# A fused attention and mixture-of-experts kernel: token tiles of four heads by four batches, and x added on VectorE in place of an identity matmul and a ScalarE copy

**Trace summary.** The page is one execution under the profiler, slowest core; times in us unless marked ns, Lnnn a source line. Parts: engine busy times, 40 slices in busy tenths (PEclk is TensorE's granted clock), DMA queues, the critical chain, the costliest instruction groups (busy, mean ns, idle before and its releaser), DMA issues.

```text
span 163.8 us, 2752 instructions
## 1 busy us (share of the span) xinstructions
PE 131.6 (80%) x733; PEld 95.1 (58%) x734; DVE 98.7 (60%) x251; ACT 67.8 (41%) x154; POOL 101.4 (62%) x97
## 2 busy tenths in 40 slices
PE   3977999999999999701769999999999999990000
PEld 1264575654545779601317889888898888870000
DVE  0879796697988965898472444344444544420364
ACT  3079760145514430519301455555565555540000
POOL 7109699959999994009476447777777774254000
PEclk9999999999999999995585999999999999999555
DMA  4949721598555600006024213332332432111895
GB/s 144 347 115 217 246 64 36 153 275 279 158 175 181 189 7 0 0 0 224 34 66 102 79 47 93 111 120 81 111 96 96 109 95 84 64 58 74 223 348 198
DMA packets 17945, 20.88 MB, mean 127 GB/s; under 512 B 2096, under 2 KB 16464, under 8 KB 17936
## 3 DMA queue, kind: packets, MB, share of 16 engines
q1 hardware_dynamic: 10464, 9.96, 20.2%
q0 software_dynamic: 2208, 6.03, 11.8%
q10 hardware_dynamic: 5264, 4.77, 9.3%
HBM read 15.62 MB, written 5.14 MB: 127 GB/s over the span
## 4 chain that ended last, share of the span: by engine, by line
PE 69%; DMA 10%; DVE 10%; POOL 5%; issue 2%; SPq 1%; ACT 1%; ACTq 1%; POOLq 0%; DVEq 0%
PE Z L826 7%; PE Z L828 7%; PE Z L827 7%; PE x_banks L932 7%; PE x_banks L931 7%; PE x_banks L930 7%; DMA wr_sb<-in_L_ffn_Wr 4%; PE Z L930 3%; PE x_banks L944 3%; PE Z L931 3%; PE Z L932 3%; DMA oT<-choice_rows 3%; POOL kx L406 3%; PE Z L965 3%; PE x_banks L870 3%; PE Z L834 2%
## 5 line engine op out<-in xcount | busy, mean ns | idle before, releaser
L429 POOL DMA_INDIRECT choice_rows<-terms,dst_row x23 | 22.6, 984 | 14.4 <-ACT terms L529 9.5
L411 POOL DMA_INDIRECT terms<-xn_rows,src_tok x23 | 22.6, 985 | 10.2 <-PE x_banks L944 5.6
L391 POOL TENSOR_TENSOR w_lo<-raw_q,w_hi 128x1536 fp32r<-128x1536 f32 x8 | 27.5, 3450 | 1.1 <-ACT w_hi L458 1.1
L554 DVE TENSOR_TENSOR terms<-Z,qx 128x640 f32<-128x640 f32 (+1 forms) x32 | 20.5, 690 | 7.6 <-PE Z L828 7.6
L554 DVE TENSOR_TENSOR C<-x_banks,C 128x256 f32<-128x256 f32 x23 | 9.8, 424 | 19.3 <-ACT C L515 19.3
L930 PE MATMUL x_banks<-w_hi,xh 128*128 x46 | 20.1, 437 | 0.0
L557 DVE TENSOR_REDUCE oT<-terms 128x128 f32<-128x1024 f32 x16 | 19.3, 1208 | 0.0
L932 PE MATMUL x_banks<-w_hi,xl 128*128 x46 | 18.6, 404 | 0.0
L931 PE MATMUL x_banks<-w_lo,xh 128*128 x46 | 18.4, 401 | 0.0
L554 DVE TENSOR_TENSOR xl<-x_banks,xh 128x256 fp32r<-128x256 f32 x23 | 9.7, 424 | 14.0 <-ACT xh L509 14.0
L515 ACT ACTIVATE C<-x_banks 128x256 f32<-128x256 f32 x23 | 8.8, 384 | 19.6 <-PE x_banks L932 19.6
(11 more groups left out here) (157 smaller groups left out, 275.3 us busy)
## 6 DMA issues: line engine op xcount, KB each, us to landing
toep<-kpad SPq DMA_DIRECT2D x16, 128.0 KB, 3.2
raw_q<-in_L_ffn_Wg ACTq DMA_DIRECT2D x6, 256.0 KB, 3.3
raw_q<-in_L_ffn_Wu ACTq DMA_DIRECT2D x6, 256.0 KB, 4.1
raw_q<-in_L_ffn_Wd ACTq DMA_DIRECT2D x6, 256.0 KB, 4.2
X<-in_x SPq DMA_DIRECT2D x2, 512.0 KB, 4.4
C<-in_ctx SPq DMA_DIRECT2D x2, 512.0 KB, 6.5
xn_rows<-raw_q SPq DMA_DIRECT2D x3, 256.0 KB, 2.4
C<-choice_rows SPq DMA_DIRECT2D x3, 256.0 KB, 4.0
```

The costliest lines, as they stand in the source:

```text
L391: nc.gpsimd.tensor_tensor(w_lo[:, e, :], w_raw[:, s, :], w_hi_f[:, e, :], ALU.subtract).then_inc(s_lo, 1)
L411: pool.indirect_dma_start(rows[:, k % 4, :], None, xn_d, bass.IndirectOffsetOnAxis(ap=src_tok[:, k:k + 1], axis=0)).then_inc(s_gath[k % 4] ...
L429: pool.indirect_dma_start(y_d, bass.IndirectOffsetOnAxis(ap=dst_row[:, n:n + 1], axis=0), ys[:, n % 4, :], None).then_inc(s_scat[n % 4], 16)
L554: return nc.vector.tensor_tensor(dst, a, b, op)
```

**Starting point.**

| what | us |
|---|---|
| median of 3 runs (lowest 165.58, highest 169.85) | 165.67 |
| the profiled execution's own time | 165.65 |
| its span in the profile | 163.8 |
| PE busy | 131.6 |
| DVE busy | 98.7 |
| ACT busy | 67.8 |
| POOL busy | 101.4 |
| first convolution starts | 15.16 |
| logits start on DVE | 65.13 |
| first transpose of a gathered block | 85.97 |
| last scatter issued | 148.42 |

**Task.**

```python
def _L0_xattn_ref(k, v, q, ssm_kernel, D, head_dim):
    kv = jnp.einsum('bhil,bhjl->bijhl', k_, v_)          # products of the 8 channels of a head
    y = causal convolution of kv with ssm_kernel along l  # by rfft and irfft of twice the length
    out = y + kv * D[None, None, None, :, None]
    out = jnp.einsum('bijhl,bhil->bjhl', out, q_)
    return out as (B, H * head_dim, L)

def _L0_ffn_ref(x, Wr, Wg, Wu, Wd):                       # 8 experts, 2 chosen for each token
    probs = softmax(x @ Wr); topk_w, topk_idx = top_k(probs, 2); topk_w /= sum(topk_w)
    for i in range(8):
        output += w_i * ((silu(x @ Wg[i]) * (x @ Wu[i])) @ Wd[i])   # w_i is 0 where i wasn't chosen

x = x + _L0_xattn_ref(ctx, ctx, _layernorm(x), ssm_kernel, D, 8)
x = x + _L0_ffn_ref(_layernorm(x), Wr, Wg, Wu, Wd)
```

**Patch.** A tile of tokens becomes four heads (32 channels) by four batches, so that the four pairs of tiles complete one after another. ctx, x and q are transposed by pair, most of them between the convolutions, into two rings of four heads (`kx`, `qx`). After heads 4, 8 and 12 the attention of that pair is transposed back, in matmuls whose right side (`fw`) holds the flip and the router's weights side by side, so that one matmul gives both the attention and its part of the logits. The identity matmul that put x into PSUM, and ScalarE's copy of the sum, give way to one VectorE addition of x and the attention from PSUM (`add_x`). Logits, choice of experts, statistics and the normalisation of a pair are done beside the next heads (`beside`). Further, VectorE alone builds all of `at_row`, in bf16, and TensorE takes them up one by one; slot numbers are split by a large-number rounding in place of integers; `src_tok` is summed directly as an integer; the loads of expert weights move to SyncE's queue; and the last loads, sums and stores go by four pairs, stores on two queues. The diff, cut to its core:

```diff
     NT = K * B
-    HALF = B // 2
+    HB = B // 2
+    NG = 4
+    HG = H // NG
...
-    out_t = out.rearrange("b p l -> p b l")
+    def tile_rows(dram, n):
+
+        half, heads = n % 2 * HB, n // 2 * HG * G
+        return dram[half:half + HB, heads:heads + HG * G, :].rearrange("b c l -> c b l")
...
+        qT = Q[:].rearrange("p b l -> p (b l)").rearrange("p (g q c) -> p g q c", g=NG, q=2 * LT)
...
+        X1_bank = [TA, TA, TA, TB]
+        X1_ps = [T[:, :, E:E + L] for T in X1_bank]
+        o_route_ps = [[T[:, :, 0:E], T[:, :, E + L:2 * CW]] for T in X1_bank]
+        q_route_ps = [T[:, :, 2 * CW:2 * CW + E] for T in X1_bank]
+        rank_ps = TA[:, 0, 0:(B + 1) * E].rearrange("p (b e) -> p b e", e=E)
+        index_ps = Z1[:, 0, 0:2 * NBLK].rearrange("p (n k) -> p n k", n=2)
...
         def _(sp):
-            for sems, dst, src in ((s_x, X, x_t), (s_ctx, C, ctx_t)):
-                for i in range(2):
-                    half = slice(i * HALF, (i + 1) * HALF)
-                    sp.dma_start(dst[:, half, :], src[:, half, :]).then_inc(sems[i], 16)
+            for g in range(NG):
+                for sems, dst, src in ((s_x, X, x), (s_ctx, C, ctx)):
+                    for n in (2 * g, 2 * g + 1):
+                        sp.dma_start(dst[:, n, :], tile_rows(src, n)).then_inc(sems[g], 16)
...
-            pool.wait_ge(s_kT, 4)
+            split_after = {5: 0, 7: 1, 9: 2, 11: 3, 13: 4, 15: 5}
+            pool.wait_ge(s_kT, 1)
             for h in range(1, H):
                 if h >= 4:
                     pool.wait_ge(s_conv, h - 3)
+                if h % HG == 0:
+                    pool.wait_ge(s_kT, h // HG + 1)
                 products(nc.gpsimd, h, h % 4).then_inc(s_kv, 1)
...
-            pool.wait_ge(s_row, 1)
-            for n in range(ROW_DVE, NT):
-                nc.gpsimd.tensor_scalar(at_row[:, n, :], iota_r[:], row_i[:, n:n + 1], None,
-                                        ALU.is_equal).then_inc(s_row1, 1)
...
+            def take_root(n):
+                act.wait_ge(s_var, n + 1)
+                nc.scalar.activation(root[:, roots[n]], var[n // 2 and 1][:, roots[n]], ACT.Sqrt).then_inc(s_root, 1)
+
+            def evacuate_k(g):
+                act.wait_ge(s_ctr, g + 1)
+                if g >= 2:
+                    act.wait_ge(s_kv, HG * (g - 1) - 1)
+                evacuate(nc.scalar.copy, kx[:, g % 2], TB[:, 0, :], 0).then_inc(s_kT, 1)
+
+            def evacuate_q(g):
+                act.wait_ge(s_qtr, g + 1)
+                if g >= 2:
+                    act.wait_ge(s_qkv, HG * (g - 1))
+                evacuate(nc.scalar.copy, qx[:, g % 2], TB[:, 1, :], LEAD).then_inc(s_qx, 1)
+                nc.scalar.copy(qT[:, g], TB[:, 1, :].rearrange("p (q c) -> p q c", c=P)).then_inc(s_qT, 1)
+
+            def normalise(n, tiles):
+                act.wait_ge(s_shift, n + 1)
+                for b in range(tiles.start, tiles.stop):
+                    nc.scalar.activation(Q[:, b, :], X[:, b, :], ACT.Identity, bias=shift[:, b:b + 1],
+                                         scale=rstd[1][:, b:b + 1]).then_inc(s_xn, 1)
...
-            for c in range(B // 2):
-                act.wait_ge(s_back, c + 1)
-                nc.scalar.copy(X[:, 2 * c:2 * c + 2, :], X1_ps[c // 2][:, c % 2 * 2:c % 2 * 2 + 2, :]).then_inc(s_kept, 1)
-            act.wait_ge(s_var, 2)
-            nc.scalar.activation(root[:], var[1][:], ACT.Sqrt).then_inc(s_root, 1)
-            act.wait_ge(s_lo, E)
-            act.wait_ge(s_shift, 1)
-            for b in range(XN_ACT):
-                nc.scalar.activation(Q[:, b, :], X1_ps[b // HALF][:, b % HALF, :], ACT.Identity, bias=shift[:, b:b + 1],
-                                     scale=rstd[1][:, b:b + 1]).then_inc(s_xn, 1)
...
+            wrap(8, 9)
+            split_hi(2)
+            wrap(10)
+            evacuate_k(3)
+            wrap(11)
+            split_hi(3)
+            evacuate_q(3)
+            wrap(12, 13)
+            split_hi(4)
+            wrap(14)
+            take_root(2)
+            wrap(15)
+            split_hi(5)
+            normalise(0, slice(0, 4))
+            split_hi(6)
+            take_root(3)
+            normalise(1, PAIR[2])
+            split_hi(7)
+            take_root(4)
+            normalise(2, PAIR[3])
...
+                n = statistics(PAIR[g])
+            dve.wait_ge(s_kT, 1)
+            first = mark(products(nc.vector, 0, 0))
+            settle(n)
+            n = aggregate(slice(2, B), 0)
+            settle(first)
+            wrap_products(nc.vector.tensor_copy, 0).then_inc(s_kv0, 1)
+            settle(n)
+            variance(slice(2, B), 0)
+            for n in reciprocal_root(slice(2, B), 0, 1):
+                settle(n)
+            step(tt(std[:], var[0][:], rstd[0][:], ALU.mult))
+            query(PAIR[1])
...
                 dve.wait_ge(s_qkv, h + 1)
...
-            def heads(numbers):
-
-                for h in numbers:
-                    weighted(h)
-                    if h:
-                        summed(h - 1)
...
+                g, hl = h // HG, h % HG
+                total(oT[:, g, :, :].rearrange("p q (j b) -> p q b j", b=HB)[:, :, :, hl * G:(hl + 1) * G],
+                      terms[:, h % 3].rearrange("p (q b) (j r) -> p q b j r", b=HB, j=G)).then_inc(s_head, 1)
+
+            def query_logits(g):
+                dve.wait_ge(s_route, g + 2)
+                tt(q_logits[:, PAIR[g], :], q_route_ps[g], std[:, PAIR[g]].unsqueeze(2).to_broadcast([P, 2, E]),
+                   ALU.mult).then_inc(s_qlog, 1)
+
+            def group_logits(g):
+                dve.wait_ge(s_back, g + 1)
+                dve.wait_ge(s_qlog, g + 1)
+                step(tt(logits[:, PAIR[g], :], o_route_ps[g][0], q_logits[:, PAIR[g], :], ALU.add))
+                tt(logits[:, PAIR[g], :], o_route_ps[g][1], logits[:, PAIR[g], :], ALU.add).then_inc(s_logit, 1)
+                dve.wait_ge(s_logit, g + 1)
+                for b in (2 * g, 2 * g + 1):
+                    last = nc.vector.max(top[:, b, :], logits[:, b, :])
+                return mark(last)
+
+            def group_members(g):
+                for b in (2 * g, 2 * g + 1):
+                    last = nc.vector.max_index(top_e[:, b, :], top[:, b, :], logits[:, b, :])
+                step(last)
+                step(tt(chosen[:, :, PAIR[g], :], iota_e[:, PAIR[g], :].unsqueeze(1).to_broadcast([P, K, 2, E]),
+                        top_e[:, PAIR[g], 0:K].rearrange("p b k -> p k b").unsqueeze(3).to_broadcast([P, K, 2, E]),
+                        ALU.is_equal))
+                tt(member[:, PAIR[g], :], chosen[:, 0, PAIR[g]], chosen[:, 1, PAIR[g]], ALU.add).then_inc(s_member, 1)
+
+            def add_x(g):
+                tt(X[:, PAIR[g], :], X1_ps[g], X[:, PAIR[g], :], ALU.add).then_inc(s_kept, 1)
+
+            def new_statistics(g):
+                dve.wait_ge(s_kept, g + 1)
+                return statistics(PAIR[g])
+
+            def beside(h):
+
+                if h == 1:
+                    nc.vector.tensor_copy(fw[:, E:CW], flip).then_inc(s_fw, 1)
+                    query(PAIR[2])
+                if h == 2:
+                    query(PAIR[3])
+                if h == 3:
+                    query_logits(0)
+                if h in (8, 12):
+                    query_logits(h // HG - 1)
+                if h == 14:
+                    query_logits(3)
+                if h in (6, 10, 14):
+                    if h == 6:
+                        dve.wait_ge(s_const, 15)
+                    settle(group_logits(h // HG - 1))
+                    group_members(h // HG - 1)
+                    add_x(h // HG - 1)
+                if h == 15:
+                    shifts(slice(0, 4))
+                if h in (7, 11, 15):
+                    pending[0] = new_statistics(h // HG - 1)
+                if h == 12:
+                    settle(pending[0])
+                    pending[0] = aggregate(slice(0, 4), 1)
+                if h == 13:
+                    settle(pending[0])
+                    variance(slice(0, 4), 1)
+                if h == 14:
+                    for n in reciprocal_root(slice(0, 4), 1, 2):
+                        settle(n)
+
+            pending = [0]
+            for h in range(H):
+                beside(h)
+                weighted(h)
+                if h:
+                    summed(h - 1)
+            settle(pending[0])
+            n = aggregate(PAIR[2], 1)
             summed(H - 1)
...
+            settle(n)
+            variance(PAIR[2], 1)
+            for n in reciprocal_root(PAIR[2], 1, 3):
+                settle(n)
+            shifts(PAIR[2])
+
+            settle(group_logits(3))
+            group_members(3)
+            add_x(3)
+            settle(new_statistics(3))
+            settle(aggregate(PAIR[3], 1))
+            variance(PAIR[3], 1)
+            ln_chain = reciprocal_root(PAIR[3], 1, 4)
...
+            settle(n)
```

(200 more changed lines are left out.)

359 lines of the change are left out of this document (142 added, 217 removed).

**Outcome.** Slower: a run takes 8.6% more time than it did.

The kernel after took 180.06 us (median of 4 runs, 178.55 to 180.87). Its ratio to the kernel before is 1.0861, with a 95% interval of 1.0718 to 1.1004: about 14 us slower, where 161.8 us was forecast. The kernel before took 165.58, 165.67, 169.85 and 170.22 us beside it, and the ratio leaves out its two slow executions, since fast ones are compared with fast ones. The profiled execution took 178.55 us, its span is 176.8 us (163.8 before).

The account below looks back on a forecast made before the run. TensorE was taken to bound the kernel from first convolution to last head, VectorE after the change. Tokens 4.1 us sooner and 0.2 us more at the end: 165.7 - 4.1 + 0.2 = 161.8 us, range 158.0 to 167.0.

Parts of the forecast that it names:

- That VectorE becomes the bound between the heads, with about 11 us of moved work: Between the heads: moved steps of about 11 us make VectorE the bound, last sum at 66.5 us against 63.2.
- That these steps cost what the same steps cost in the trace of before: Steps moved between the heads: logits and choice about 1.3 us a round, additions 0.65, statistics 0.7, queries 0.35 each.
- the strongest way to the other side: Between heads: extra VectorE steps and transposes stall convolutions, 0.5 us a head, 169.5 us; slower by over 2%: 0.13.
- That VectorE doesn't wait for convolutions between the heads: Between the heads: 16 x 2.45 us plus about 11 us of moved work, with no term for convolution waits.
- That the heads start 1.4 us sooner: Before the first head: only one pair is transposed ahead, so heads start about 1.4 us sooner, at 16.3 us.
- That the tokens follow 10.1 us after the last sum: Routing after the last sum at 66.5 us: tokens known at about 76.6 us, 4.1 us sooner than before.
- That VectorE's addition of x pays: Between the heads: identity matmuls, 4 x 0.86 us, go; VectorE gains three additions of x, 0.65 us each.
- That the blocks and the end stay the same: After the tokens: the 23 blocks and their matmuls unchanged; last sums and stores may cost 0.2 us more.

**Why the prediction was wrong.**

**The main cause.** The change was forecast at 161.8 us and took 180.06, against 165.67 for the kernel before. What made it slow is that it moved the statistics and the choice of experts, small VectorE instructions with all operands in SBUF, into the time in which GpSimd still splits the experts' weights, 3.4 us an instruction. An addition or a product of VectorE whose operands all lie in SBUF stands until GpSimd's instruction has ended. In the kernel after four of them, of 2 or 4 elements a partition, took 1.2, 3.2, 2.85 and 2.88 us, and each ended within 0.03 us of a GpSimd subtraction; elsewhere they take 0.16 to 0.2 us. With GpSimd's subtractions taken away (and ScalarE's casts moved ahead) the kernel took 167.38 us, 1.1% over the one before, where the kernel after was 8.6% over it. With the same order of casts and the subtractions in place it took 179.56 us, 14.2 us of it such waits. Cutting four of the subtractions into six instructions each, and nothing else, cut those four VectorE instructions to at most 0.64 us, and the time to 175.27 us.

Both sides of the collision are of the change's own making. The small instructions moved forward, and the subtractions moved back: the last ended at 63.30 us before and at 87.42 us after, since ScalarE now casts the last two experts' weights behind normalisations that wait for VectorE. These two subtractions made the two waits behind the last sum, 5.3 of the 9.3 us.

The Trainium skill, page "SBUF — State Buffer", section "Who interferes with whom", states that a VectorE instruction with two SBUF inputs, or a `tensor_scalar` in a two-port mode, and a GpSimd instruction that reads SBUF lock each other out for a whole instruction, and that `tensor_reduce` on this chip never does. The traces agree: `tensor_tensor`, `tensor_scalar` and `scalar_tensor_tensor` in SBUF waited, while the reductions kept their 1207 ns (1208 before), and the products with the convolutions in PSUM their 829 and 546 ns (832 and 547 before), beside GpSimd's work.

Point by point:

- **That VectorE becomes the bound between the heads, with about 11 us of moved work:** right in the mechanism, and near in size partly by luck. I forecast 50.2 us from the first head to the last sum. Without GpSimd's subtractions it was 50.8 us (19.38 to 70.2), but as three misses that cancel: a head took VectorE 2.32 us, as heads without a wait did before the change, and not 2.45 (2.1 us less in all), the moved work about 12 us and not 11, and 2.0 us of waits for convolutions, which I had put at nothing, came on top.
- **That these steps cost what the same steps cost in the trace of before:** this is the step that failed. There they ran after the last subtraction, with GpSimd idle (it stood 10.45 us between its last subtraction and its next work). Priced in their new place they carry 9.3 us more: 4.0 before the last sum and 5.3 after it. I named stalls between the moved steps and the heads as the strongest way to the other side, but as stalls of the convolutions and not as VectorE standing for GpSimd, and at 0.5 us a head, 8 us in all, where both kinds of wait together came to 15.0. (By 16 heads it would have been 169.8 us and not 169.5.)
- **That VectorE doesn't wait for convolutions between the heads:** wrong by a smaller amount. After the first head VectorE waited 5.7 us for them, 3.4 at head 8, whose products GpSimd made late: it stood 1.9 us before each subtraction for a cast that ScalarE had queued behind the wrap copy of GpSimd's own last product. About 1.8 of the 3.4 us is TensorE's clock, 0.57 in that convolution, after TensorE had stood idle for 1.4 us. With the casts moved ahead these waits fell to 1.1 us, and the time didn't change (179.56 us), since the waits for GpSimd grew from 9.3 to 14.2 us.
- **That the heads start 1.4 us sooner:** wrong by 2.3 us. VectorE began on head 0 0.9 us later (18.63 for 17.75). The first convolution did start sooner, at 14.72 us instead of 15.16, but by 0.4 us and not 1.4. The loads of x and ctx are 16 issues of 0.65 us in a row instead of 4; but with them on two queues, and the subtractions in pieces and the casts ahead in both kernels, the gain was 0.4%, which can't be told from nothing, as the first convolution then stood for its wrapped products. The other 1.3 us is the convolution itself: VectorE could begin 3.9 us after its start instead of 2.6. Its first third took 1.80 us instead of 0.98, after TensorE had stood idle for 3.7 us; the granted clock was 0.72 in that stretch (12 to 18 us), 1.00 before the change.
- **That the tokens follow 10.1 us after the last sum:** it was 16.5 us, of which 5.3 are waits for GpSimd. With the subtractions taken away it was 12.2 us, 1.0 of it a wait for the last logits, against 17.6 before the change, so the shorter routing is real. The 16 compares took 2.68 us, not 1.6: 0.17 us each, as much as one of them took in f32 before the change (857 ns for five). TensorE's matmuls on them, which take them up one by one, ran 2.58 us, with a granted clock of 0.57 from 85 to 98 us.
- **That VectorE's addition of x pays:** right. With the identity matmuls and ScalarE's copy put back (in the kernel without subtractions) it was 172.20 us instead of 167.38, with the flip and the router's weights as two matmuls in place of one. The change that the kernel is named after isn't what made it slow.
- **That the blocks and the end stay the same:** right, 77.5 us for 77.8.

The terms add up: 2.3 us (start), 4.0 + 5.3 (waits for GpSimd), 5.7 (late convolutions), 1.0 (moved work, 12 us for 11) and 1.1 (compares), less 2.1 (16 heads at 2.32 us for 2.45) and 0.5 at the end, are 16.8 us. The profiled execution, 178.55 us, missed the forecast by 16.8. The waits for GpSimd are the largest part of the miss, but not the whole: without the subtractions the kernel still took 5.6 us more than 161.8, 3.1 of them at the start (19.38 us for 16.3) and about 2 between the last sum and the tokens.

What stays open: how much of the 1.1% (0.7 to 1.5) that remains without the subtractions is due to ScalarE's stand-in copies, and whether the kernel would beat the old one if the subtractions were given another place in time, all done before the small steps begin. Neither was tried.

**What to carry to other kernels.**

Before small VectorE steps are moved into a stage, look at what GpSimd does there, and at whether the change moves that too: a VectorE addition, product, comparison or copy with its operands in SBUF is priced with the rest of the GpSimd instruction that it meets, not with its own 0.16 us, and a chain of small ones can pay at each link. It could be read before the change: the kernel before already had a product of 8 elements a partition that took 1.21 us on VectorE, and a copy of 240 elements that took 1.22 us, each ending within 0.2 us of a GpSimd product. Shorter GpSimd instructions cut a single long wait, but each of the following instructions then waits for a piece of its own (eleven waits of about 0.5 us in place of four of 1.0 to 3.0); work on GpSimd that isn't on the path is best finished before the chain starts.

VectorE's and GpSimd's timelines of the kernel before:

```profile
13.79 1.22 DVE L302 COPY C<-C 128x240 f32<-128x240 f32 x1
14.93 1.21 DVE L554 TENSOR_TENSOR std<-var,rstd 128x8 f32<-128x8 f32 x1
```

```profile
12.64 2.23 POOL L295 TENSOR_TENSOR C<-kx 128x640 f32<-128x640 f32 x1 [8.09 <-ACT kx L311]
14.83 2.50 POOL L295 TENSOR_TENSOR kv<-kx 128x640 f32<-128x640 f32 x2
```

**What the runs showed of the hardware.**

- `bn_aggr` isn't held up: at 84.27 us two of them took 0.25 us while GpSimd's subtraction of 84.00 to 87.42 us ran, and the `tensor_scalar` right behind them took 2.88. With the casts ahead, two `max` (0.24 us) and each `max_index` (0.16 us) took their usual time from 68.13 us on, beside subtractions that ran from 66.57 to 73.39 us, and the comparison behind them took 1.27 us instead of 0.19. With the subtractions in pieces a `reciprocal` of 4 elements took its usual 0.16 us at 70.36 us, beside pieces that ran from 69.08 to 73.22 us, and the product behind it 0.64 us.
- Even an instruction of 2 elements a partition is held up for the whole rest of GpSimd's, 2.7 us of its 2.85. Two query tiles of 256 elements each, 0.74 us as a rule, took 3.79 us beside a subtraction and the product behind it (24.46 us, with the casts ahead).
- Cutting 1536 columns into six instructions cost GpSimd 0.7 to 0.8 us: 4.14 to 4.25 us in place of 3.44.
